# Group normalization plus a wavelet pyramid: level 1 to 3 from centred values, scaled last, in a pipeline one step deep

## What was changed

- Level 1 leaves PSUM centred and not scaled (bias only). Levels 2 and 3 are made from it, and the last adds multiply by `r`.
- Level 2's filter along the row moves from VectorE to TensorE: six 256-column matmuls with strided reads, four weight matrices, where there were two.
- The sums of the row ends go from GpSimd into the mean's PSUM accumulation: three small matmuls where there was one.
- Level 1 has weights of 64 columns for each half of the output partitions, seven such matmuls and one of 128 columns, each 512 elements long, where there were eight of 128 columns.
- The lines that go are those of the kernel above; the diff leaves out most of them.
- All of a group's last work runs one step after its first (`LAG = 1`). Within a step TensorE waits for the fixed level 1 of the same group. The order on ScalarE is moments, right part of the group before, evacuation of level 1, root, bottom part of the group before, evacuation of level 2.
- Loads and stores are in two halves of 1 MB each; the bottom half is stored as soon as it is scaled. Loads are asked for seven groups ahead.

```diff
-LAG_COEF = 1
-LAG_L1 = 2
-LAG_L2 = 3
-AHEAD = 4
+LAG = 1
+AHEAD = 7
...
+    out_dram = groups(out).rearrange("(l k) p c f n -> l k f p c n", k=SLOTS)
...
         def _(sp):
...
+            def store(lap, k):
+                n = lap * SLOTS + k
+                sp.wait_ge(scaled, n + 1)
+                sp.dma_start(out_dram[lap, k, 1], half_of(k, 1)).then_inc(x_stored[k], 16)
+                sp.wait_ge(l1_added, n + 1)
+                sp.wait_ge(l2_added, n + 1)
+                sp.dma_start(out_dram[lap, k, 0], half_of(k, 0)).then_inc(x_stored[k], 16)
+            def load(lap, slot):
                 if later(lap, 0, 1):
...
+                    sp.wait_ge(x_stored[slot], 16 * HALVES * lap)
+                for f in range(HALVES):
+                    sp.dma_start(half_of(slot, f), x_dram[lap, slot, f]).then_inc(x_loaded[slot], 16)
+            def step(lap, k, last=False):
+                store(lap, k)
+                if later(lap * SLOTS, k, 1) and not (last and k + AHEAD >= SLOTS):
+                    load(lap + (k + AHEAD) // SLOTS, (k + AHEAD) % SLOTS)
             for k in range(SLOTS):
                 load(0, k)
...
+            for lap in range(LAPS):
+                for k in range(SLOTS):
+                    step(lap, k, last=lap == LAPS - 1)
             for slot in range(SLOTS):
...
+            ordered(nc.gpsimd.tensor_scalar(w2_first2[:], w2_first[:], 2.0, 0.0, ALU.mult, ALU.add))
+            ordered(nc.gpsimd.tensor_scalar(w2_second2[:], w2_second[:], 2.0, 0.0, ALU.mult, ALU.add))
...
+            def coefs(base, k):
+                b = k % 2
+                c = slice(b, b + 1)
+                n = base + k
+                pool.wait_ge(r0_ready, n + 1)
+                if later(base, k, 2):
+                    pool.wait_ge(scaled, n - 1)
+                    pool.wait_ge(l1_added, n - 1)
+                    pool.wait_ge(l2_added, n - 1)
+                nc.gpsimd.tensor_tensor(newt[:, b, 0:1], r0[:, c], r0[:, c], ALU.mult).then_inc(newt_step, 1)
+                nc.gpsimd.tensor_tensor(newt[:, b, 3:4], r0[:, c], half_t[:], ALU.mult)
+                pool.wait_ge(newt_step, 3 * n + 1)
+                nc.gpsimd.tensor_tensor(newt[:, b, 1:2], newt[:, b, 0:1], ve[:, c], ALU.mult).then_inc(newt_step, 1)
+                pool.wait_ge(newt_step, 3 * n + 2)
+                nc.gpsimd.tensor_tensor(newt[:, b, 2:3], three[:], newt[:, b, 1:2],
+                                        ALU.subtract).then_inc(newt_step, 1)
+                pool.wait_ge(newt_step, 3 * n + 3)
+                nc.gpsimd.tensor_tensor(r[:, c], newt[:, b, 2:3], newt[:, b, 3:4], ALU.mult).then_inc(r_ready, 1)
+                pool.wait_ge(r_ready, n + 1)
+                nc.gpsimd.tensor_tensor(r_plus1[:, c], r[:, c], one[:], ALU.add)
+                nc.gpsimd.tensor_tensor(negmr[:, c], negm[:, c], r[:, c], ALU.mult).then_inc(coef_ready, 1)
             def step(lap, u):
                 base = lap * SLOTS
+                k = u - LAG
+                if exists(base, k):
+                    coefs(base, k)
                 if exists(base, u):
                     b = u % 2
...
+                    c = slice(b, b + 1)
+                    n = base + u
+                    pool.wait_ge(negm_ready, n + 1)
                     if later(base, u, 2):
...
+                        pool.wait_ge(l1_ready, n - 1)
+                        pool.wait_ge(l1_fixed, n - 1)
+                    nc.gpsimd.tensor_tensor(negm_e[:, c], negm[:, c], edge[:], ALU.mult)
+                    nc.gpsimd.tensor_tensor(col_fix[:, b], negm[:, c].to_broadcast([P, TOP]), col_t[:],
+                                            ALU.mult).then_inc(negm_e_ready, 1)
+                    pool.wait_ge(negm_e_ready, n + 1)
                     pool.wait_ge(l1_ready, n + 1)
...
+                    col = l1[:, b].rearrange("p c s w -> p (c s) w")[:, :, 0]
+                    nc.gpsimd.tensor_tensor(col, col, col_fix[:, b], ALU.add).then_inc(l1_fixed, 1)
...
+            def rstd(base, k):
+                d = slice(k % 2, k % 2 + 1)
+                dve.wait_ge(std_ready, base + k + 1)
+                if later(base, k, 2):
+                    dve.wait_ge(coef_ready, base + k - 1)
+                nc.vector.reciprocal(r0[:, d], std[:, d])
+                nc.vector.tensor_scalar(ve[:, d], var_ps[:, d], EPS, None, ALU.add).then_inc(r0_ready, 1)
+            def finish(base, k):
+                b = k % 2
+                d = slice(b, b + 1)
+                top = rows(k % SLOTS)[:, 0:TOP]
+                l1v = l1[:, b].rearrange("p c s w -> p (c s) w")
+                dve.wait_ge(r_ready, base + k + 1)
+                dve.wait_ge(l1_fixed, base + k + 1)
+                right, below = top[:, :, W2:W1], top[HP:P, :, 0:W2]
+                nc.vector.scalar_tensor_tensor(right, l1v[:, :, W2:W1], r[:, d], right, ALU.mult, ALU.add)
+                nc.vector.scalar_tensor_tensor(below, l1v[HP:P, :, 0:W2], r[HP:P, d], below, ALU.mult,
+                                               ALU.add).then_inc(l1_added, 1)
+                dve.wait_ge(l3_ps_ready, base + k + 1)
+                img = top.rearrange("p (c s) w -> p c s w", s=RPP)
+                for s in range(RPP):
+                    level = l2_ps[b][HP * s:HP * (s + 1), 0:CG * W2].rearrange("p (c w) -> p c w", c=CG)
+                    corner = img[0:HP, :, s, 0:W2]
+                    last = nc.vector.scalar_tensor_tensor(corner, level, r[0:HP, d], corner, ALU.mult, ALU.add)
+                last.then_inc(l2_added, 1)
             def step(lap, u):
                 base = lap * SLOTS
                 b = u % 2
...
+                k = u - LAG
                 make = exists(base, u)
                 if make:
...
+                    dve.wait_ge(x_loaded[u], 16 * HALVES * (lap + 1))
                     if later(base, u, 2):
                         dve.wait_ge(l1_ps_ready, base + u - 1)
...
                     v = rows(u)
                     nc.vector.scalar_tensor_tensor(h1[:, b], v[:, :, 0:W:2], 2.0, v[:, :, 1:W:2], ALU.mult,
                                                    ALU.add).then_inc(h1_part, 1)
...
+                if exists(base, k):
+                    rstd(base, k)
                 if make:
                     dve.wait_ge(h1_part, base + u + 1)
                     nc.vector.scalar_tensor_tensor(h1[:, b, :, 1:W1], v[:, :, 1:W - 2:2], 1.0, h1[:, b, :, 1:W1],
                                                    ALU.mult, ALU.add,
...
+                                                   accum_out=hsum[:, b:b + 1]).then_inc(h1_ready, 1)
                     dve.wait_ge(h1_ready, base + u + 1)
                     hp = h1[:, b].rearrange("p (i s) w -> p i s w", s=RPP)
...
+                    av = a1[:, b].rearrange("p f c w -> p (f c) w")
+                    nc.vector.scalar_tensor_tensor(av, hp[:, :, 0], 2.0, hp[:, :, 1], ALU.mult,
                                                    ALU.add).then_inc(a1_ready, 1)
                 if exists(base, k):
...
+                    finish(base, k)
...
+            def mean(base, u):
+                b = u % 2
+                pe.wait_ge(h1_ready, base + u + 1)
+                if later(base, u, 1):
+                    pe.wait_ge(negm_ready, base + u)
+                dst = mean_ps[:, 0:ROWS]
+                nc.tensor.matmul(dst, mean_w[:], h1[:, b, :, 0], start=True, stop=False)
+                nc.tensor.matmul(dst, mean_w[:], rows(u)[:, :, W - 1], start=False, stop=False)
+                nc.tensor.matmul(mean_ps[:, 0:1], mean_w[:], hsum[:, b:b + 1], start=False,
+                                 stop=True).then_inc(mean_ready, 1)
+            def level1(base, u):
+                b = u % 2
+                hv = h1[:, b].rearrange("p (f c s) w -> p f c s w", f=HALVES, s=RPP)
+                av = a1[:, b]
+                even, odd = l1_ps[b][:, 0], l1_ps[b][:, 1]
+                even_t, even_b, odd_t, odd_b = even[0:HP], even[HP:P], odd[0:HP], odd[HP:P]
+                prev, mid, nxt = w1_prev[:, 0:HP], w1_even[:, 0:HP], w1_odd[:, 0:HP]
+                if later(base, u, 2):
+                    pe.wait_ge(l1_ready, base + u - 1)
+                nc.tensor.matmul(even, w1_prev[:], hv[:, 0, :, 1], start=True, stop=False)
+                nc.tensor.matmul(odd_t, mid, hv[:, 0, :, 1], start=True, stop=False)
+                nc.tensor.matmul(even_b, prev, hv[:, 1, :, 1], start=False, stop=False)
+                pe.wait_ge(a1_ready, base + u + 1)
+                nc.tensor.matmul(even_t, mid, av[:, 0], start=False, stop=True)
+                nc.tensor.matmul(odd_b, mid, hv[:, 1, :, 1], start=True, stop=False)
+                nc.tensor.matmul(odd_t, nxt, av[:, 0], start=False, stop=True)
+                nc.tensor.matmul(even_b, mid, av[:, 1], start=False, stop=True)
+                nc.tensor.matmul(odd_b, nxt, av[:, 1], start=False, stop=True).then_inc(l1_ps_ready, 1)
+            def variance(base, u):
+                b = u % 2
```

(225 more changed lines are left out.)

65 lines of the change are left out of this document (4 added, 61 removed).

## The computation

```python
def _wavelet_pyramid(x, levels=3):
    k1 = jnp.array([0.25, 0.5, 0.25], dtype=x.dtype)
    K = jnp.outer(k1, k1)[None, None]
    result = x
    for level in range(levels):
        sh, sw = (H // 2 ** level, W // 2 ** level)
        temp = result[:, :, :sh, :sw].reshape(B * C, 1, sh, sw)
        approx = conv(temp, K, padding='SAME')
        down = approx[:, :, ::2, ::2][:, :, :sh // 2, :sw // 2]
        result = result.at[:, :, :sh // 2, :sw // 2].set(down)
    return result
...
def _gn(v, G=16, eps=1e-5):
    g = v.reshape(B_, G, C_ // G, H_, W_)
    m = jnp.mean(g, axis=(2, 3, 4), keepdims=True)
    s = jnp.var(g, axis=(2, 3, 4), keepdims=True)
    return ((g - m) / jnp.sqrt(s + eps)).reshape(v.shape)

x = x + _wavelet_pyramid(_gn(x))
```

## The kernel as it stood

| what | before |
|---|---|
| median of the timed runs | 1384.03 us (1376.03 to 1384.83) |
| the profiled execution | 1390.85 us, span 1389.1 us |
| PE, DVE, ACT, POOL busy | 1221.4, 1185.6, 1162.9, 696.2 us |
| moved | 537.02 MB, mean 387 GB/s |
| one step in the middle (second pass to second pass of VectorE, 698.94 to 709.28) | 10.34 us |
| DVE: level 2's two filter passes (L324, L334), mean of one | 703 and 687 ns |
| DVE waits before the level 3 adds (L366), before level 2's filter (L324) | 104.1 and 70.3 us in total |
| ACT: the two evacuations of level 1 (L493, L495), mean of one | 761 and 765 ns |
| ACT: evacuation of level 2 (L467), mean of one | 384 ns |
| PE: 256-column matmuls of level 2 (L436, L437) | 2 a step |
| PE: mean (L393), busy in total | 50.3 us |
| POOL: `col_fix` (L281), mean of one | 2018 ns |

### Profiler output for the unedited kernel

How to read it: one execution, slowest core, us unless ns; L and a number is a source line. 1 busy time by engine, 2 the same in 40 slices (tenths; PEclk the granted TensorE clock), 3 DMA queues, 4 the chain that set the end, 5 groups by cost and what they waited for, 6 DMA issues and landing times.

```text
span 1389.1 us, 16672 instructions
## 1 busy us (share of the span) xinstructions
PE 1221.4 (88%) x4096; PEld 663.7 (48%) x4096; DVE 1185.6 (85%) x1536; ACT 1162.9 (84%) x1282; POOL 696.2 (50%) x1575
## 2 busy tenths in 40 slices
PE   5898989889898889899898988989889889898995
PEld 2444444444444444454444544444444445444543
DVE  4887898898888888988989888888988988888884
ACT  4887888888888888888888888888888888887884
POOL 4454545455454555555455455555545445555551
PEclk9999999999999999999999999999999999999998
DMA  9699999999999999999999999999999999999976
GB/s 377 234 408 350 414 406 409 386 397 405 376 410 383 393 393 387 407 408 409 403 408 408 405 374 372 411 404 409 408 389 411 407 369 404 375 410 378 401 298 269
DMA packets 135180, 537.02 MB, mean 387 GB/s; under 512 B 4096, under 2 KB 4096, under 8 KB 135168
## 3 DMA queue, kind: packets, MB, share of 16 engines
q1 hardware_dynamic: 135168, 536.89, 98.0%
HBM read 268.44 MB, written 268.44 MB: 386 GB/s over the span
## 4 chain that ended last, share of the span: by engine, by line
issue 46%; POOL 40%; DVE 5%; ACT 4%; PE 3%; POOLq 1%; ACTq 0%; DVEq 0%
POOL col_fix L281 15%; POOL sums L256 6%; POOL newt L270 5%; POOL newt L267 4%; DVE h L329 3%; POOL l L288 2%; POOL r L275 1%; POOL newt L272 1%; POOL negmr L277 1%; ACT l L495 1%; ACT l L493 1%; DVE a L340 1%; POOL negmr_e L280 1%; POOL r_plus L278 1%; PE mean_ps L393 1%
## 5 line engine op out<-in xcount | busy, mean ns | idle before, releaser
L482 ACT ACTIVATE squares<-xs,negm 128x4096 bf16<-128x4096 f32 x128 | 474.7, 3709 | 4.2
L313 DVE SCALAR_TENSOR_TENSOR h<-xs 128x2048 f32<-128x2048 f32 x128 | 291.8, 2279 | 8.9 <-DMA xs<-x_dram 8.9
L329 DVE SCALAR_TENSOR_TENSOR h<-xs,h 128x2040 f32<-128x2040 f32 x128 | 292.7, 2286 | 0.1
L256 POOL TENSOR_TENSOR sums<-h,xs 128x8 f32<-128x8 f32 x128 | 91.6, 716 | 388.1 <-DVE h L329 388.1
L500 ACT ACTIVATE xs<-xs,negmr,r_plus 128x2048 f32<-128x2048 f32 x128 | 267.1, 2087 | 0.0
L281 POOL TENSOR_TENSOR col_fix<-negmr,col_t 128x2 f32<-128x2 f32 x128 | 258.3, 2018 | 0.0
L366 DVE TENSOR_TENSOR xs<-l_ps,xs 64x256 f32<-64x256 f32 x256 | 107.9, 421 | 105.8 <-PE l_ps L410 104.1
L393 PE MATMUL mean_ps<-sums,mean_w 128*128 128x9 f32 x256 | 50.3, 269 | 152.7 <-POOL sums L256 152.7
L267 POOL TENSOR_TENSOR newt<-r 128x1 f32<-128x1 f32 x128 | 73.8, 576 | 170.6 <-DVE ve L349 170.5
L340 DVE SCALAR_TENSOR_TENSOR a<-h 128x1024 f32<-128x1024 f32 x128 | 158.2, 1236 | 0.1
L501 ACT ACTIVATE xs<-xs,negmr,r_plus 128x1024 f32<-128x1024 f32 x128 | 157.9, 1234 | 0.0
(11 more groups left out here) (79 smaller groups left out, 2043.4 us busy)
## 6 DMA issues: line engine op xcount, KB each, us to landing
xs<-x_dram SPq DMA_DIRECT2D x128, 2048.0 KB, 12.9
y_dram<-xs SPq DMA_DIRECT2D x128, 2048.0 KB, 8.6
```

Source lines behind the costliest of these rows:

```text
L256: nc.gpsimd.tensor_tensor(sums[:, b, 0:ROWS], h1[:, b, :, 0], rows(u)[:, :, W - 1], ALU.add).then_inc(sums_ready, 1)
L313: nc.vector.scalar_tensor_tensor(h1[:, b], v[:, :, 0:W:2], 2.0, v[:, :, 1:W:2], ALU.mult, ALU.add).then_inc(h1_part, 1)
L329: nc.vector.scalar_tensor_tensor(h1[:, b, :, 1:W1], v[:, :, 1:W - 2:2], 1.0, h1[:, b, :, 1:W1], ALU.mult, ALU.add, accum_out=sums[:, b, RO ...
L482: nc.scalar.activation(squares[:], xs[:, u % SLOTS, :], ACT.Square, bias=negm[:, b:b + 1], accum_out=sumsq[:, b:b + 1]).then_inc(sumsq_rea ...
```

## Forecast, written ahead of the run

No engine full: a step was one loop of 10.3 us, above the transfers' floor near 1335. 129 x 10.3 = 1329 plus 25 to 30 us of start and end gave about 1356 us, 8 times in 10 between 1330 and 1425.

## On the chip

The edit cost 2.0% of the run time.

The changed kernel takes 1411.96 us (median of 10 runs, 1411.54 to 1412.45), the kernel before 1384.43 us over its 10 runs (1376.03 to 1397.44): a ratio of 1.0203 (95% interval 1.0177 to 1.0229), so it is slower by 2%. The forecast was 1356 us.

The account below looks back on a forecast made before the run.

Parts of the forecast that it names:

- Halves with 64-column weights run side by side: Level 1 on TensorE: matmuls with 64-column weights writing different halves were needed to run side by side, giving 3.9 us, not 6.9.
- The forecast of 1690 us without it: Strongest rival: halves do not overlap, level 1 stays 6.9 us, a step takes 12.9 us; no chance of its own given.
- Level 1 costs 3.9 us and is ready as ScalarE gets there: Level 1 on TensorE: 0.86 + 7 x 0.43 = 3.9 us in place of 6.9, finished when ScalarE comes to it.
- The loop over ScalarE's moments is 10.25 us: One step from the mean: ScalarE's reading, squares, scaling and evacuation, GpSimd's fix, TensorE's level 2 and mean, hand-overs: 10.25 us.
- The other loop, over VectorE's second pass, is 10.2 us: One step: ScalarE's 4.0 + 1.15 + 1.35, root and reciprocal 0.6, second pass 2.3, mean 0.6, hand-overs 0.2: 10.2 us.
- Start and end, 25 to 30 us: Time added to 129 steps: 25 to 30 us; shorter lag takes two steps away, stores begin about 20 us sooner.
- A milder rival, GpSimd held up behind VectorE, 0.5 us a step and 1420 us: GpSimd's work delayed behind VectorE, costing 0.5 us a step, 1420 us in all; no chance of its own given.

## Review

### Why the prediction was wrong

It gave 1356 us and the kernel took 1411.96. The main cause of the measured loss is the order of TensorE's work with a lag of one step. Level 2 of a group waits for the group's own level 1 to be evacuated by ScalarE and fixed by GpSimd, and the next group's mean, level 3 and level 1 stand behind it. This closed loop takes 10.77 us a step where the kernel before took 10.34. With level 2 and what follows moved one step later, and nothing else changed, the step was 10.36 us and the kernel took 1359.52 us. The traces show the sums against the kernel before: +54.6 us over 127 steps; long steps that are gone and a shorter end give back 39 us; the start takes 5. The transfers did not set the pace: between 400 and 1300 us the DMA share was 1.02 at 389 GB/s in the changed kernel, and 1.02 at 404 GB/s with level 2 a step later.

- *Halves with 64-column weights run side by side.* Right: the trace has the two of a pair starting at 712.12 us both. The Trainium skill, "TensorEngine Tiling (Array Packing)", section Key Properties, says that different tiles can load weights and multiply in parallel; the trace agrees. The forecast of 1690 us without it was the right rival in kind: with one pair of three undone by order alone the kernel took 1527.35 us in one run.
- *Level 1 costs 3.9 us and is ready as ScalarE gets there.* This is the step that failed. Level 1 took 4.54 us, and 4.65 to the start of its evacuation. The forecast counted seven half-width matmuls at half of 0.86 us each. But seven make three pairs, and the last has no partner and held TensorE for 0.95 us until the next matmul's start; the full-width first one has a pitch of 0.96. In the step whose mean starts at 709.52 us ScalarE was free at 715.52 (714.37 plus a pitch of about 1.15) and started at 715.81. The loop through level 1 was written out only for the rival without overlap. With the forecast's own 3.9 us in it, it would be 9.75 us and hand-overs, the shorter one; as measured, with mean 0.64, level 3 1.00, level 1 4.65, evacuation and fix 1.66 and level 2 2.82, it fills the 10.77 us, while the loop over ScalarE's moments has 0.29 us to spare.
- *The loop over ScalarE's moments is 10.25 us.* It measured 10.77. From the end of one mean to the next: ScalarE's moments and right part with hand-over 5.28 (5.15 given), the wait for level 1 0.29 (none given), evacuation and fix 1.66 (1.70), level 2 2.82 (2.6), mean 0.72 (0.6 plus 0.2). Level 1's lateness is over half of the miss of 0.52 us. The rest is mostly level 2: its first matmul has a pitch of 0.56 us and the others 0.45, where 0.43 was given. An estimate from these rows: without the 0.29 us the step would be 10.48 us and the time about 1375 us, so the forecast would still have been 19 us short.
- *The other loop, over VectorE's second pass, is 10.2 us.* Near in size: once level 2 was out of the way it set 10.36 us. It did not run over ScalarE's squares and right part, as forecast, but over level 1 (4.65 us with hand-over), for which ScalarE waited there too.
- *Start and end, 25 to 30 us.* With 129 x 10.77 = 1389.3 they were 20.5 us of the span and 22.6 of the time. The end, from the last second pass on, is 10.4 us shorter than before, about one step and not two; the first store came 14 us sooner, not 20.
- *A milder rival, GpSimd held up behind VectorE, 0.5 us a step and 1420 us.* The time is near, the cause is not the one measured; that it came near is luck. GpSimd's first Newton operation did grow from 576 to 2112 ns: it now starts beside VectorE's second pass (2273 ns) and ends with it, and VectorE waits 80.3 us in all for what follows. But the chain that ended last has 2% of GpSimd, and with level 2 a step later this wait stayed (80.4 us) while the kernel took 1359.52 us.
- *Not seen: the kernel before had 14 long steps, 29 us above the usual one.* In the ten of 12.5 to 13.0 us the granted clock was 0.86 or 0.87, in the four of 11.2 to 11.9 us it was 1.00. The changed kernel has none after the start, and its ten runs lie within 0.9 us, where those of before spread over 21. Why the clock fell there and not in the changed kernel was not tested. The version with the later level 2 has none either after its start. Its profiled span of 1357.0 us is 32 us below that of the kernel before (1389.1); 29 of them are these steps, while its usual step, 10.36 us, is no shorter than 10.34.

### What to carry to other kernels

When a lag is shortened, write out each loop in which an in-order engine waits in the middle of its own list, with every item behind the wait, for the hoped-for case and not only for the bad one. When matmuls are to run in pairs, count the pairs: one without a partner is paid in full. If the work that waits can belong to a neighbouring group, a lag of one step for that part alone is cheap: here it brought 52 us, and the end became no longer (24.3 us from the last second pass on, in place of 24.8). When work is taken from TensorE, look at the granted clock: here less work came with a slower engine, and 1762 us.

### What the runs showed of the hardware

- Matmuls on different halves of the output overtake each other: where level 1's matmuls of one half were listed together, one of the other half still started beside the first of them (700.77 and 700.76 us), 0.85 us ahead of an earlier one in the program (701.62). The Trainium skill, "TensorE: Matmul & The Clock Gate", section The mechanism, has matmuls in strict order; in this trace the order holds for each half, and the measurement decides.
- Less work on TensorE came with a lower granted clock. The changed kernel, with 9.38 us busy in a step of 10.77 and one wait (1.39 us, ahead of level 2), was granted 0.996 (1412 us). With four matmuls fewer a step, 1.8 us, it had a second wait (1.21 us, ahead of the mean), was granted 0.756 and took 1762 us. With the first wait filled by matmuls whose result nobody reads it was granted 0.982 and took 1378 us. In one slow stretch of the 1762 us run the clock was 0.54 of full speed, close to the lower of its two levels (1.2 of 2.4 GHz), and one pass of a 512-column matmul took up to 1.12 us in place of 0.59. Which of the two, less work or the second wait, brought the clock down was not separated.
